# Four fused gated layers: reciprocals of the later denominators on VectorE, a deviation by GpSimd's power, and small reorderings

### Which function is being tuned?

```python
def bi_wkv(r, k, v, w, u, time_emb):          # all four layers; here k = v = side input
    tf = sigmoid(sum(time_emb, -1))
    decay = exp(-exp(w)) * (0.5 + 0.5 * tf)
    ek = exp(min(k, 30)); ekv = ek * v
    # nf, df: forward scans of ekv and ek with decay; nb, db: backward scans
    euk = exp(min(u + k, 30))
    num = nf + nb - ekv + euk * v
    den = df + db - ek + euk
    return sigmoid(r) * (num / max(den, 1e-8)) * (0.8 + 0.2 * tf)

# L0 ffn: shared silu expert + 2 of 8 routed experts (inner size 176)
# L1 ffn: rms norm * gamma, 8-bit activation cut, ternary weights W / mean|W|
# L2 ffn: bitlinear(256 -> 1024), silu, gelu, layer norm, bitlinear(1024 -> 256)
def layer_norm(x, g, b):
    mu = mean(x); var = mean((x - mu) ** 2)
    return (x - mu) * rsqrt(var + 1e-5) * g + b
# L3 ffn: gated gelu in float8, 256 -> 2 x 1024 -> 256
```

### Which lines change?

- The reciprocals of the denominators of layers 1, 2 (one instruction of 512 elements) and 3 (256 elements) are made by VectorE's `reciprocal`, ahead of gates 1 and 3; ScalarE's logarithm/exponential pairs go. The output scale, which the exponential carried as a bias, goes into the matrix that transposes the gates (`scaled`) and into the one that adds up numerator 3.
- The layer norm's deviation is made by GpSimd with an addition and a power in place of ScalarE's logarithm and exponential. ScalarE loads two tables less; the last table is loaded ahead of the second layer's ternary weights.
- The absolute sum of the last weight is one instruction in place of two; that of the first weight goes ahead of the last silu, its total into TensorE's routed products, its mean and inverse ahead of `scan_back(1, 1)` on VectorE.
- The copy of layer 1's turned y goes from ScalarE to VectorE, and gate 2 goes behind it. The second weight's total goes behind layer 1's product, its mean and inverse behind the sum into x.
- The products of layer 2's first matrix run half by half.
- The bias and norm rows are repeated by the host over 128 partitions; before, the DMA's source was one row, broadcast.

```diff
@@ GpSimd
+            pool.wait_ge(out_scale, 1)
+            nc.gpsimd.tensor_scalar(scaled[:], idf, out_half, None, ALU.mult).then_inc(scaled_done, 1)
+            pool.wait_ge(scaled_done, 1)
             for c in range(CH):
-                nc.gpsimd.tensor_scalar(wide_gamma[:, c], idf, gamma[:, c:c + 1], None, ALU.mult).then_inc(gamma_done, 1)
+                nc.gpsimd.tensor_scalar(wide_gamma[:, c], scaled[:], gamma[:, c:c + 1], None, ALU.mult).then_inc(
+                    gamma_done, 1)
...
+            ternary(0)
             pool.wait_ge(sumsq, 1)
             nc.gpsimd.tensor_tensor(s_(0, RR), s_(0, SS), half[:, 0:1], ALU.pow).then_inc(rms, 1)
-            ternary(0)
...
             ternary(2, slice(0, HID))
+            pool.wait_ge(h_var, 1)
+            link(nc.gpsimd.tensor_tensor(ln[:, 0:1], bn2[:, 1:2], half[:, 4:5], ALU.add))
+            nc.gpsimd.tensor_tensor(ln[:, 1:2], ln[:, 0:1], half[:, 1:2], ALU.pow).then_inc(h_std, 1)
             pool.wait_ge(h_norm, 2)
@@ ScalarE
-            def recip(dst, src):
-                link(nc.scalar.activation(dst, src, ACT.Ln))
-                nc.scalar.activation(dst, dst, ACT.Exp, scale=-1.0, bias=log_scale).then_inc(recip_done, 1)
...
             for b in range(UP_BANKS):
+                if b == UP_BANKS - 1:
+                    weights_abs(0)
                 act_e.wait_ge(up_done, b + 2)
...
-            tables_of(LN_EXP)
-            weights_abs(0)
-            act_e.wait_ge(den_sum, 2)
-            recip(mix[:, 1:3, :, 0], mix[:, 1:3, :, 0])
             tables_of(GELU)
             weights_abs(1)
...
             square_y(1)
+            ternary_out(0, 1)
             weights_abs(2)
-            ternary_out(0, 1)
-            act_e.wait_ge(y_turned, 1)
-            nc.scalar.activation(y_t[:].rearrange("p c t -> p (c t)"), turn_y_ps, ACT.Identity,
-                                 bias=half_one[:]).then_inc(y_copied, 1)
-            weights_abs(3)
...
-            weights_abs(4)
+            weights_abs(3)
...
-            tables_of(LN_EXP)
-            act_e.wait_ge(h_var, 1)
-            link(nc.scalar.activation(ln[:, 0:1], bn2[:, 1:2], ACT.Ln, bias=half[:, 4:5]))
-            nc.scalar.activation(ln[:, 1:2], ln[:, 0:1], ACT.Exp, scale=-0.5).then_inc(h_std, 1)
-            act_e.wait_ge(den3_sum, 1)
-            recip(mix[:, 3, :, 0], den3_ps)
+            tables_of(GELU_TANH)
             ternary_out(2, 4, slice(0, HID))
...
-            tables_of(GELU_TANH)
@@ VectorE
-                nc.vector.scalar_tensor_tensor(gates[:, l], mix[:, l, :, 0], floor, num, ALU.min, ALU.mult).then_inc(
+                nc.vector.scalar_tensor_tensor(gates[:, l], mix[:, l, :, 0], 1.0 / FLOOR, num, ALU.min, ALU.mult).then_inc(
                     gate_ready, 1)
+            def recip(dst, src):
+                nc.vector.reciprocal(dst, src).then_inc(recip_done, 1)
+            def copy_turned(l):
+                dve.wait_ge(y_turned, l)
+                nc.vector.tensor_scalar(y_t[:].rearrange("p c t -> p (c t)"), turn_y_ps, HALF_ONE, QMAX, ALU.subtract,
+                                        ALU.min).then_inc(y_copied, 1)
...
             weigh(2)
+            weight_scale(0)
             scan_back(1, 1)
             scan_forward(2, 1)
-            dve.wait_ge(out_scale, 2)
+            dve.wait_ge(den_sum, 2)
+            recip(mix[:, 1:3, :, 0], mix[:, 1:3, :, 0])
             gate(1)
             scan_back(2, 1)
...
-            mean = sent(weight_mean(0))
             dve.wait_ge(gam_ready, 1)
-            top_y = sent(peak(0, y_gam[:]))
-            after(mean)
-            weight_inverse(0)
-            after(top_y)
+            link(peak(0, y_gam[:]))
...
             rounded(0, y_r[:], y_gam[:], y_quant)
+            scan_forward(3, 0, (1,))
+            copy_turned(1)
+            gate(2)
             dequant(0)
-            scan_forward(3, 0, (1,))
-            weight_scale(1)
-            gate(2)
             dve.wait_ge(out_done, 1)
...
             nc.vector.scalar_tensor_tensor(x[:], out_ps[1], s_(0, DQ), x[:], ALU.mult, ALU.add).then_inc(x_ready, 1)
+            weight_scale(1)
             scan_forward(3, 1)
...
+            dve.wait_ge(den3_sum, 1)
+            recip(mix[:, 3, :, 0], den3_ps)
             gate(3)
@@ TensorE
             def turn_gate(l):
+                pe.wait_ge(scaled_done, 1)
...
-                    mm = nc.tensor.transpose(gate_ps[l][:, c * P:(c + 1) * P], gates[:, l, c], idf)
+                    mm = nc.tensor.matmul(gate_ps[l][:, c * P:(c + 1) * P], gates[:, l, c], scaled[:], start=True,
+                                          stop=True)
...
                 pe.wait_ge(weighted, b + 1)
                 if b:
                     pe.wait_ge(ld_dn[b], 16)
+                if b == 1:
+                    weights_total(0)
                 for r in bank_tiles(b):
                     mm = down(SHARED + r)
             mm.then_inc(down_done, 1)
             turn_gate(1)
-            weights_total(0)
             turn_gamma()
...
-            pe.wait_ge(w_scale, 1)
-            weights_total(1)
             turn_y(1)
...
             mm.then_inc(out_done, 1)
+            pe.wait_ge(w_scale, 1)
+            weights_total(1)
             turn_gate(2)
...
-            for c in range(CH):
-                pe.wait_ge(w_quant, 2 + c)
-                for n in range(2):
+            for n in range(2):
+                for c in range(CH):
+                    if n == 0:
+                        pe.wait_ge(w_quant, 2 + c)
                     mm = nc.tensor.matmul(hid_ps[n], y_t[:, c], w21q[:, c, n * HALF:(n + 1) * HALF], start=(c == 0),
                                           stop=(c == CH - 1))
-                    if c == CH - 1:
-                        mm.then_inc(z_done, 1)
+                mm.then_inc(z_done, 1)
...
-            add_up(num3_ps, 3, 1, num3_sum)
+            add_up(num3_ps, 3, 1, num3_sum, scaled[:])
@@ host
-        "vec_in": a["L2_ffn_b2"].reshape(1, C),
-        "rows_in": np.concatenate([a[f"L2_ffn_{n}"] for n in ("b1", "ln_g", "ln_b")]).reshape(1, 3 * HID),
+        "vec_in": repeat(a["L2_ffn_b2"]),
+        "rows_in": repeat(np.concatenate([a[f"L2_ffn_{n}"] for n in ("b1", "ln_g", "ln_b")])),
```

More of the change, by code:

```diff
@@ L51 @@
 Q = len(H_PIECES)
-ABS_PIECES = ((0, 0, CH * C), (1, 0, HID), (1, HID, 2 * HID), (2, 0, 3 * C), (2, 3 * C, 2 * HID))
+ABS_PIECES = ((0, 0, CH * C), (1, 0, HID), (1, HID, 2 * HID), (2, 0, HC * C))
 BACK_OF = (0, 1, 0, 2)
@@ L116, in build @@
         wide_gamma = sb("wide_gamma", [P, CH, P])
+        scaled = sb("scaled", [P, P])
         up_w = sb("up_w", [P, CH * UP])
@@ L227, in build @@
         ld_dn = [sem(f"ld_dn{b}") for b in range(UP_BANKS)]
-        ident_done, zeros_done, turns_done, gamma_done, dn_zeroed = (
-            sem(n) for n in ("ident_done", "zeros_done", "turns_done", "gamma_done", "dn_zeroed"))
+        ident_done, zeros_done, turns_done, scaled_done, gamma_done, dn_zeroed = (
+            sem(n) for n in ("ident_done", "zeros_done", "turns_done", "scaled_done", "gamma_done", "dn_zeroed"))
         ld_w1b = sem("ld_w1b")
@@ L269, in up_at @@
             return INNER + b * PER_BANK * P if b else 0, INNER + bank_tiles(b).stop * P
-        out_half, floor, log_scale = tf[:, 4:5], tf[:, 6:7], tf[:, 7:8]
+        out_half, log_scale = tf[:, 4:5], tf[:, 7:8]
         SS, SS2, PEAK, M127, RR, INV, STEP, SCALE, DQ = range(9)
@@ L718, in _ @@
                 nc.vector.tensor_tensor(y0[:, c], gates[:, 0, c], num0_ps[:, c], ALU.mult).then_inc(y0_ready, 1)
-            dve.wait_ge(out_scale, 1)
-            nc.vector.tensor_scalar(floor, out_half, 1.0 / FLOOR, None, ALU.mult).then_inc(out_scale, 1)
             scan_forward(1, 0)
@@ L811, in _ @@
             back_of(3, 0, 0)
-            dve.wait_ge(y_turned, 2)
-            nc.vector.tensor_scalar(y_t[:].rearrange("p c t -> p (c t)"), turn_y_ps, HALF_ONE, QMAX, ALU.subtract,
-                                    ALU.min).then_inc(y_copied, 1)
+            copy_turned(2)
             dequant(1)
@@ L936, in weights_total @@
             def weights_total(i):
-                pieces = ((0,), (1, 2), (3, 4))[i]
+                pieces = ((0,), (1, 2), (3,))[i]
                 pe.wait_ge(w_abs, pieces[-1] + 1)
@@ L952, in turn_y, with add_up @@
                 mm.then_inc(y_turned, 1)
-            def add_up(dst, l, k, signal):
+            def add_up(dst, l, k, signal, unit=idf):
                 for c in range(CH):
-                    nc.tensor.matmul(dst[:, c], idf, mix[:, l, c, k], start=True, stop=False)
-                    nc.tensor.matmul(dst[:, c], idf, bonus[:, l, c, k], start=False, stop=False)
-                    mm = nc.tensor.matmul(dst[:, c], idf, back[:, BACK_OF[l], c, k, 0:TOK], start=False, stop=True)
+                    nc.tensor.matmul(dst[:, c], unit, mix[:, l, c, k], start=True, stop=False)
+                    nc.tensor.matmul(dst[:, c], unit, bonus[:, l, c, k], start=False, stop=False)
```

(5 more changed lines are left out.)

### What did one profiled run look like?

The page is one execution under the profiler, slowest core; times in us unless marked ns, Lnnn a source line. Parts: engine busy times, 40 slices in busy tenths (PEclk is TensorE's granted clock), DMA queues, the critical chain, the costliest instruction groups (busy, mean ns, idle before and its releaser), DMA issues. The chain is left out here.

```text
span 55.6 us, 995 instructions; the slowest of 8 cores (54.8 to 55.6 us)
## 1 busy us (share of the span) xinstructions
PE 45.6 (82%) x315; PEld 39.5 (71%) x316; DVE 44.5 (80%) x125; ACT 38.9 (70%) x76; POOL 24.3 (44%) x49
## 2 busy tenths in 40 slices
PE   2999999999999999998556259999866578999900
PEld 2999997999899888897423037999754347777700
DVE  3059868788999997948699999999999969999330
ACT  1764908998204999989689991999998798657000
POOL 4708992440985557604849540034019990000000
PEclk9999999999999999999999655558999999999997
DMA  0798899999999999997999899965410000000002
GB/s 0 173 223 251 239 288 281 289 331 344 318 396 390 283 295 375 418 313 108 131 248 302 283 342 295 313 248 206 183 59 12 0 0 0 0 0 0 0 8 86
DMA packets 3129, 11.16 MB, mean 201 GB/s; under 512 B 492, under 2 KB 1180, under 8 KB 2484
## 3 DMA queue, kind: packets, MB, share of 16 engines
q1 hardware_dynamic: 2836, 10.92, 65.5%
q10 hardware_dynamic: 288, 0.19, 1.3%
HBM read 10.97 MB, written 0.13 MB: 200 GB/s over the span
## 5 line engine op out<-in xcount | busy, mean ns | idle before, releaser
L921 PE MATMUL ps<-ones 128*128 128x128 f32 x64 | 11.4, 336 | 2.1 <-DVE ones L683 1.0
L921 PEld LDWEIGHTS ps<-ones 128*128 128x128 f32 x64 | 10.2, 240 | 2.8 <-DVE ones L683 1.0
L626 DVE TENSOR_TENSOR_SCAN back<-row,ps 128x255 f32<-128x255 f32 x16 | 10.0, 664 | 0.2 <-ACT row L505 0.2
L360 POOL TENSOR_SCALAR raw<-raw,w_inv 128x1024 f32<-128x1024 f32 (+1 forms) x5 | 5.1, 1033 | 8.8 <-DVE w_inv L649 5.5
L966 PE MATMUL ps<-y,up_w 128*128 128x128 f32 x52 | 6.8, 282 | 0.0
L966 PEld LDWEIGHTS ps<-y,up_w 128*128 128x128 f32 x52 | 6.1, 192 | 0.2
L622 DVE TENSOR_TENSOR_SCAN mix<-ps,row 128x128 f32<-128x128 f32 x16 | 5.9, 405 | 0.0
L985 PE MATMUL ps<-dn_w,h 128*128 128x256 f32 x26 | 5.8, 379 | 0.0
L985 PEld LDWEIGHTS ps<-dn_w,h 128*128 128x128 f32 x26 | 4.9, 190 | 0.6
L461 ACT ACTIVATE w_abs_out<-raw 128x1024 bf16<-128x1024 f32 (+3 forms) x5 | 4.8, 963 | 0.0
L537 ACT ACTIVATE act<-ps 128x512 f32<-128x512 f32 (+1 forms) x3 | 1.7, 561 | 3.3 <-PE ps L966 3.2
(11 more groups left out here) (175 smaller groups left out, 112.0 us busy)
## 6 DMA issues: line engine op xcount, KB each, us to landing
gate_raw<-in_w_gate SPq DMA_DIRECT2D x2, 1024.0 KB, 27.4
raw<-in_l_w SPq DMA_DIRECT2D x2, 512.0 KB, 13.0
raw<-in_l_w SPq DMA_DIRECT2D x1, 1024.0 KB, 15.7
rows<-in_rows_in SPq DMA_DIRECT2D x1, 1024.0 KB, 23.3
lin_raw<-in_w_lin SPq DMA_DIRECT2D x1, 1024.0 KB, 29.5
up_w<-in_w_up SPq DMA_DIRECT2D x1, 688.0 KB, 6.6
dn_w<-in_w_dn SPq DMA_DIRECT2D x1, 640.0 KB, 10.1
up_w<-in_w_up SPq DMA_DIRECT2D x1, 512.0 KB, 7.9
```

Of the source, the lines that this page charges most:

```text
L360: nc.gpsimd.tensor_scalar(raw[i][:, part], raw[i][:, part], w_inv[:, i:i + 1], ROUND, ALU.mult, ALU.add).then_inc(w_round, 1)
L626: return nc.vector.tensor_tensor_scan(back[:, BACK_OF[l], c, k, 0:T - 1][:, ::-1], row[:, c, k, 1:T][:, ::-1], decay(l, c, T - 1), 0.0, AL ...
L921: nc.tensor.matmul(ps[:, bank, 0:P], ones[:], ones[:], start=True, stop=True)
```

### How long did it take before?

| what | value |
|---|---|
| time before, median of 3 runs | 58.56 us (57.41 to 58.81) |
| time of the profiled execution | 57.39 us |
| its span on the slowest core | 55.6 us (cores: 54.8 to 55.6) |
| granted TensorE clock, median of die 0 / die 1 | 0.934 / 0.938 |
| busy: TensorE / VectorE / ScalarE / GpSimd | 82% / 80% / 70% / 44% |

### What was predicted before the run?

Bound: first stage by the chain from the last routed products through VectorE to the first cut of y; near the end, VectorE's queue. 58.6 + 4.2 - 0.4 + 1.6 = 64.0, stated as 63.6 us for a somewhat shorter loop; range 58.3 to 65.2.

### What happened to the run time?

Change in run time: +11.5%.

| | before | after |
|---|---|---|
| median time | 58.14 us (57.10 to 59.26, 10 runs) | 64.22 us (63.61 to 65.03, 10 runs) |
| ratio | | 1.1152, 95% interval 1.108 to 1.1225 |
| profiled execution / its slowest span | 57.39 / 55.6 us | 65.01 / 63.2 us |
| busy TensorE / VectorE / ScalarE / GpSimd | 45.6 / 44.5 / 38.9 / 24.3 us | 50.3 / 50.0 / 33.4 / 26.4 us |

The change makes the kernel slower by 11.5%. The medians are of all executions; the ratio and its interval leave out the disturbed ones, that are clearly slower or have one die behind the other at a lower clock, and the profiled execution after (65.01 us) is one of these.

The account below looks back on a forecast made before the run.

Parts of the forecast that it names:

- the prediction's other side: Ahead of gates 1 and 3: reciprocals cost only 0.6 and 0.4 us, time 58.6 us, not slower; chance of within 2% 0.21.
- the reciprocal loops over the elements: VectorE's reciprocals ahead of gates 1 and 3: each further element costs about 8 ns, so 512 take 4.2 us, 256 2.1.
- a depth paid once: VectorE's reciprocals: the 8 ns are paid once per instruction, not per element, so they cost 0.6 and 0.4 us.
- the mis-sized term: Length of VectorE's reciprocals: 4.2 us for 512 elements ahead of gate 1, 2.1 us for 256 ahead of gate 3.
- The stall for the first weight total: Stage one: VectorE waits 0.9 us after the last weighing, as the total sits behind four of eleven routed tiles on TensorE.
- The first cut of y: Layer 1, VectorE: 4.2 us later, from 0.9 stall, 0.3 mean and inverse, 4.2 reciprocal, less 1.2 absorbed by idle time.
- The give-back of 0.4: VectorE's copy, the earlier ternary weights and the mean that left its place return about 0.4 us.
- The deviation costs nothing: Layer norm: the deviation by GpSimd's power lands while VectorE centres, so it adds no time.
- The late reciprocal: End of layer 2, ahead of gate 3: 256 elements take 2.1 us; the sum into x waits only 0.5, so +1.6 us.
- The base of 58.6 us: The time of the kernel before the change, to which the forecast added its terms: 58.6 us.

### Why was the prediction right, and where its steps were not?

The prediction was 63.6 us, with a chance of 0.72 for slower by over 2%; measured were 64.22 us, 11.5% slower. The main cause is the one it named: VectorE's reciprocal over whole tensors. With the reciprocals alone put back on ScalarE the kernel took 58.20 us. With a plain multiplication of the same form in their places it took 58.54 us; that is also the prediction's other side, a reciprocal of 0.6 and 0.4 us and a time of 58.6, made real (0.61 and 0.41 us).

- **That the reciprocal loops over the elements** was read from one-element instructions that took 8 ns more than their plain neighbours (162 against 154 ns). It held: 3.33 us for 512 elements where a plain operation takes 0.61, that is 6.2 ns for each further element where the plain one has about 1. But the 8 ns alone could not tell a loop from a depth paid once; that the right one was given the greater chance was a judgement. The Trainium skill, "VectorE: DVE Perf Modes", section "First, the fixed hardware budget", says that the reciprocal is an iterative divide on two of the slices with a repeat count of 8. The trace, with its 6.2 ns, agrees that it iterates.
- **Its size** was the mis-sized term: 4.2 and 2.1 us predicted, 3.33 and 1.75 measured. The difference read was 8 ns, and the two plain instances alone are 7 ns apart (154 and 147).
- **The stall for the first weight total**, predicted as 0.9 us, was 0.92: TensorE's order, four of eleven routed tiles ahead of it, could be counted. But with the reciprocals and the deviation back on ScalarE the way from the last weighing of the routed products to the first cut of y was 5.38 us, against 5.31 before the change: the stall is absorbed, as the prediction had it, by the 1.2 us (0.36 and 0.81) that VectorE had stood idle between the two.
- **The first cut of y** (VectorE's first step of layer 1 that waits for the gate) came 3.0 us later than before (predicted 4.2). The shorter loop makes 0.9 of the difference; the gate itself took 0.42 us in place of 0.64, and the stage began 0.15 us earlier.
- **The give-back of 0.4**, from the copy on VectorE and the earlier weights, was there at layer 1's sum into x (2.99 us late became 2.53), and 0.9 was then lost: at layer 2's z it was 3.40. The mean and inverse of the second weight now stand ahead of the next cut of y (0.26 us), GpSimd's ternary weights come later and overlap the rounding, which takes 0.65 us in place of 0.35, and the dequantising scale waits 0.24 us for GpSimd. This was not forecast.
- **"The deviation costs nothing"**, because GpSimd would finish while VectorE centres the hidden values (1.42 us), was wrong. At the length they have in quiet (0.19 and 0.57 us), the addition and the power would have fitted; they took 0.75 and 0.95, and VectorE waited 0.52 us. With the reciprocals on ScalarE, putting these two back there as well took the kernel from 58.20 to 57.64 us (0.5 us by the traces).
- **The late reciprocal**, ahead of the last gate and predicted at +1.6, cost 1.2 us directly: 1.75 less the 0.51 that VectorE had waited there.
- **TensorE's clock was missing from the sum.** VectorE's reciprocals left TensorE idle for 2.97 and 1.66 us. Behind the first gap six of eight cores, behind the second five, showed the lower level (granted clock 0.50). Products of ones, whose results nobody reads, in both gaps gave 1.05 us back (63.17 us) with the reciprocals still there. The Trainium skill, "TensorE: Matmul & The Clock Gate", section "What's actually happening", says that the array's clock is throttled by default and that activity releases it. The trace agrees: the granted clock was 0.50 behind the idle gaps, and 1.00 there on all cores once they were filled.

So the main mechanism was right, and that the total came out near is in part luck, because errors cancelled. The loop was over-priced by 1.2 us (4.2 + 2.1 against 3.33 + 1.75). The clock, the deviation and the time lost behind layer 1, 1.1 + 0.5 + 0.9 us, were left out. The base of 58.6 us, a median of three executions, was 0.4 above the median of ten: the forecast was 5.0 us over its base, and the medians differ by 6.1.

The two table loads of 1.28 us and the logarithms and exponentials that the change removes took 5.3 us of ScalarE, but they were not on the path: without them, and with plain multiplications of 0.61 and 0.41 us on VectorE, the kernel took 58.54 us, no less than the 58.20 us with them back for the reciprocals. In the changed kernel ScalarE sits idle 3.6 us ahead of the square of y.

### What carries over to other kernels?

Price an operation at the size it will have before moving it to the engine on the path. A pair of instances of one element, one plain and one not (8 ns apart here), hints at a loop but cannot tell it from a depth paid once; one instance of 256 or 512 elements can (6.2 ns for each element here). Table loads on an engine with slack cost nothing here; count where the work goes, not what is removed. And when a wait for TensorE grows by one or two microseconds, add what its clock takes afterwards, on the slowest core. Filling one of two such gaps took 0.25 us off, within the spread of the runs; filling both took 1.05.

### What did the runs show of the hardware?

VectorE's reciprocal: 163 ns for one element, 1747 for 256, 3328 for 512 (float32, 128 partitions), 6.2 ns per further element, from PSUM (256) as from SBUF (512). A plain multiplication of the same form took 414 and 614 ns.

GpSimd's small instructions stretch beside VectorE's large ones. GpSimd on core 0, after:

```profile
41.45 0.75 POOL L425 TENSOR_TENSOR ln<-bn,half 128x1 f32<-128x1 f32 x1 [0.35 <-DVE bn L832]
42.29 0.95 POOL L426 TENSOR_TENSOR ln<-ln,half 128x1 f32<-128x1 f32 x1
```

and VectorE beside it:

```profile
41.41 1.42 DVE L837 SCALAR_TENSOR_TENSOR hid<-hid,bn,rows 128x512 f32<-128x512 f32 x2
```

The addition of one element took 0.75 us here and 0.19 where VectorE ran short instructions. In the kernel before a power of one element took 0.57 us in quiet and the addition that folds two sums 0.19 (cores 0 and 2):

```profile
25.14 0.57 POOL L407 TENSOR_TENSOR st<-st,half 128x1 f32<-128x1 f32 x1 [2.44 <-ACT y_sq L480]
```

```profile
42.50 0.19 POOL L423 TENSOR_TENSOR st<-st 128x1 f32<-128x1 f32 x1
```

Beside VectorE's large instructions the addition ended at 42.20, just behind the first of VectorE's two (41.41 plus half of 1.42, 42.12), and the power, started at 42.29, ended at 43.24, behind the second (42.83). The other way round, VectorE's rounding of 256 elements of y took 0.35 us with GpSimd idle (before the change) and 0.65 beside its ternary weights (after). The Trainium skill, "SBUF — State Buffer", section "SBUF: two separate sides", says that the two engines share a port pair as an exclusive lock, held for the whole instruction, and that VectorE's operations with two SBUF inputs take it against a GpSimd operation that reads SBUF. The ends of the addition and of the power, each behind one of VectorE's, agree. So a "free" scalar step on GpSimd was 0.19 us (addition) or 0.57 us (power) in quiet and 0.75 or 0.95 beside VectorE's large instructions.

TensorE's low clock hit the cores unevenly: in one execution of the changed kernel, four of eight cores ran the last layer's float8 products in 2.4 to 2.5 us and four in 3.3 to 3.5, in the same program behind the same gap.
